# New orders for the loads and for every engine's queue in an eight-core graph network kernel

## The diff under test

The load order is made anew: the first `x` leads, then the columns, `wv_t` and `k2`; the bias rows follow `k1` and the second `x`; the masks come behind `wv`. At the start TensorE runs 13 products of zeros where it ran 4, and 3 of them before the first weighted product where there were 8 before the attention columns and 4 behind the first hops; `biases()` and `attention1()` move behind the first weighted product. GpSimd's `masks(n)` now waits for `bias_T` of the pair two before and stands ahead of `power(2, 1)`. The groups for scores, attention and values of the two graphs may now stand apart in TensorE's queue or have waits of their own. The queues of all engines are reordered throughout, and the PSUM banks are given out anew. No operation on data is added or dropped: the products of zeros are 16 in all before and after, but stand in other places. The middle of the diff, of the same kind, is left out.

```diff
--- before.py
+++ after.py
@@ -31,7 +31,7 @@
     BIG = 2.0 ** 127
     SCALE = float(DH) ** -0.5
     LA = 0.33
-    WARM_UP = 4
+    WARM_UP = 13
...
@@ -303,39 +303,39 @@
                 sp.wait_ge(*upto("x4_1", n))
                 sp.dma_start(pair_rows(out, n), x4[:, :, :]).then_inc(sem["out_done"], 16)
 
-            load_bias_rows()
+            load_x(1)
             load_columns()
-            load_weight("k1")
-            load_x(1)
             load_wv_t()
             load_weight("k2")
+            load_weight("k1")
+            load_x(2)
+            load_bias_rows()
+            load_adj(1)
+            load_weight("k0")
+            load_x(3)
             load_w1_t()
+            load_adj_t(1)
+            load_weight("g2")
+            load_weight("g1")
             load_weight("w1")
-            load_weight("k0")
-            load_x(2)
-            load_adj(1)
-            load_adj_t(1)
-            load_weight("g1")
-            load_x(3)
+            load_weight("g3")
+            load_weight("wq")
             load_adj(2)
-            load_weight("g2")
-            load_weight("wq")
-            load_weight("g3")
+            load_x(4)
             load_weight("wk")
-            load_x(4)
+            load_adj_t(2)
             load_adj(3)
+            load_adj(4)
+            load_adj_t(3)
             load_weight("wv")
+            load_masks()
+            load_adj(5)
+            load_x(5)
             load_weight("wout")
-            load_adj_t(2)
-            load_adj_t(3)
-            load_adj(4)
-            load_masks()
-            load_x(5)
-            load_adj(5)
+            load_x(6)
+            load_adj_t(4)
             load_adj(6)
-            load_x(6)
             load_adj(7)
-            load_adj_t(4)
...
@@ -344,8 +344,8 @@
             load_adj_t(6)
             load_adj_t(7)
             store(2)
+            load_adj_t(8)
             store(3)
-            load_adj_t(8)
             store(4)
             store(5)
             store(6)
@@ -372,6 +372,7 @@
 
                 for q in range(4):
                     again(gp, f"row_max{q}", n, 2)
+                again(gp, "bias_T", n, 2)
                 if n == 1:
...
@@ -420,84 +421,84 @@
             power(1, 1)
             power(0, 4)
             power(1, 2)
-            distance(1)
+            masks(1)
             power(2, 1)
-            x2_bias(1)
             power(1, 3)
             power(0, 5)
+            distance(1)
+            x2_bias(1)
             power(0, 6)
             power(1, 4)
             x2_bias(2)
             power(2, 2)
-            masks(1)
+            x3_bias(1)
+            power(3, 1)
+            x2_bias(3)
+            power(2, 3)
+            power(1, 5)
...
@@ -685,215 +686,215 @@
                 act.wait_ge(*upto(f"PV{g}", n))
                 copy(ot_hi[:, g, :, :], bank(f"PV{g}", n)).then_inc(sem[f"ot{g}_hi"], 1)
 
+            high_part("k2", D)
+            attention0_hi()
+            f_h0(1)
             high_part("k1", D)
-            attention0_hi()
-            high_part("k2", D)
-            f_h0(1)
-            high_part("w1", D)
-            attention1_hi()
-            high_part("k0", D)
             f_sup2(1)
             f_row_logit(1)
+            high_part("k0", D)
             f_exp0(1)
+            f_h0(2)
+            attention1_hi()
+            high_part("g2", D)
+            f_trans_T(1)
             high_part("g1", D)
-            f_trans_T(1)
-            f_h0(2)
             f_agg1(1)
-            high_part("g2", D)
+            high_part("w1", D)
             f_sup2(2)
             f_row_logit(2)
             f_exp0(2)
...
@@ -1189,351 +1190,351 @@
                 dve.scalar_tensor_tensor(x4[:, g, :], bank(f"W{g}", n)[:, 0:D], LA, x3_biased[:, g, :], ALU.mult, ALU.add)\
                     .then_inc(sem[f"x4_{g}"], 1)
 
+            f_stats0(1)
+            f_apply0(1)
+            attention_bias()
+            low_part("k2", D)
+            attention0_lo()
+            f_h0_lo(1)
+            f_stats0(2)
+            low_part("k1", D)
+            f_apply0(2)
             biases()
-            f_stats0(1)
-            low_part("k1", D)
-            f_apply0(1)
-            attention0_lo()
-            low_part("k2", D)
-            f_h0_lo(1)
-            attention_bias()
+            low_part("k0", D)
+            f_transition(1)
+            f_stats0(3)
+            f_h0_lo(2)
+            low_part("g2", D)
+            f_cap(1)
+            f_apply0(3)
+            low_part("g1", D)
             attention1_lo()
             low_part("w1", D)
-            low_part("k0", D)
-            f_stats0(2)
-            f_cap(1)
-            f_transition(1)
-            f_apply0(2)
-            f_stats0(3)
-            low_part("g1", D)
-            f_h0_lo(2)
-            f_apply0(3)
-            low_part("g2", D)
             f_hops(1)
             f_x1(1)
             f_stats1(1)
             f_transition(2)
             f_apply1(1)
             f_h0_lo(3)
...
@@ -1892,339 +1893,338 @@
             pe.wait_ge(sem["const_set"], 1)
             keep_clock(WARM_UP)
             pe.wait_ge(sem["const_set"], 3)
-            biases()
-            keep_clock(8)
+            attention_constant()
             attention0()
             f_transpose0(1)
-            attention_constant(bias_rows=1)
-            attention1()
-            f_hop2_hi(1, att0=1)
+            keep_clock(3)
+            f_hop2_hi(1)
             f_hop2_lo(1)
+            biases(c0=1, att0=1)
+            f_logits0(1)
+            f_transpose0(2)
             f_hop1(1)
-            f_logits0(1, att1_cols=1)
+            attention1(sup2=1)
+            f_trans_T(1, h0_lo=1)
             f_hop0(1, sup2=1)
-            keep_clock(4)
-            f_trans_T(1, h0_lo=1)
-            f_transpose0(2, bias_rows=1)
             f_agg1(1)
-            f_hop2_hi(2, sup2=1)
+            f_hop2_hi(2, h0_lo=2, bias_rows=1)
             f_agg0(1)
             f_hop2_lo(2)
-            f_logits0(2, h0_lo=2)
             f_transpose0(3, trans_T=1)
-            f_hop0(2, sup2=2)
-            f_hop1(2, sup2=2)
-            f_transpose1(1, trans=1)
+            f_logits0(2, trans=1)
+            f_hop1(2, agg1=1)
+            f_hop0(2, bias_rows=1)
             f_trans_T(2, trans=2)
-            f_hop2_hi(3, c0=1, x1=1)
+            f_transpose1(1, att1_cols=1)
             f_agg1(2)
+            f_hop2_hi(3, sup2=2, h0_lo=3)
             f_hop2_lo(3)
             f_agg0(2)
-            f_wh_hi(1, sup2=3, h1_lo=1)
-            f_transpose0(4, agg1=2)
-            f_logits0(3, h0_lo=3)
+            f_logits0(3, sup2=2)
+            f_wh_hi(1, agg1=2, sup2=3)
             f_wh_lo(1)
-            f_logits1(1, x1=2)
-            f_hop1(3, sup2=3)
-            f_trans_T(3, trans=3)
-            f_hop0(3, wh=1, wh_logits=1)
+            f_hop0(3, trans_T=2)
+            f_logits1(1, h1_lo=1)
+            f_transpose0(4, sup2=3)
+            f_hop1(3, x1=2)
+            f_trans_T(3, wh=1, wh_logits=1)
+            f_hop2_hi(4, x1=1, masked1=1)
             f_agg1(3)
-            f_attend1(1, h0_lo=4)
+            f_attend1(1, trans=3)
+            f_transpose1(2, agg1=3)
             f_agg0(3)
...
-            s_transpose_p(2, 7, exps1=7)
-            s_transpose_p(1, 7, exps3=7)
-            s_transpose_p(0, 7, k_01=8, k_23=8)
-            s_transpose_p(3, 7, exps0=7)
-            s_dots(0, 8, q=8, k_01=8, k_23=8, exps2=7)
-            s_dots(1, 8)
-            s_attend(0, 7, attn_T3=7, attn_T0=7)
-            s_attend(1, 7)
-            s_values(0, 8, attn_T1=7, attn_T2=7)
+            s_transpose_p(0, 7, exps1=7)
+            s_transpose_p(2, 7, h3_lo=8)
+            s_transpose_p(1, 7, exps2=7)
+            s_transpose_p(3, 7, q=8)
+            s_dots(0, 8, k_01=8, k_23=8, q=8)
+            s_dots(1, 8, attn_T0=7, k_01=8, k_23=8)
+            s_attend(0, 7, attn_T2=7)
+            s_attend(1, 7, attn_T1=7)
+            s_values(0, 8, attn_T3=7, exps3=7)
             s_values(1, 8)
-            s_project_hi(0, 7, exps0=8)
-            s_transpose_p(0, 8, exps1=8)
+            s_project_hi(0, 7, exps1=8)
+            s_transpose_p(0, 8, exps0=8)
+            s_transpose_p(1, 8, ot0_lo=7)
             s_project_lo(0, 7)
-            s_transpose_p(1, 8, ot1_lo=7)
-            s_project_hi(1, 7, exps2=8)
+            s_project_hi(1, 7, ot1_lo=7)
+            s_transpose_p(2, 8, attn_T1=8)
             s_project_lo(1, 7)
-            s_transpose_p(2, 8, exps3=8)
-            s_transpose_p(3, 8, ot0_lo=7)
-            s_attend(0, 8, attn_T1=8)
-            s_attend(1, 8, v=8)
+            s_transpose_p(3, 8, attn_T0=8)
+            s_attend(0, 8, exps3=8)
+            s_attend(1, 8, exps2=8)
             s_project_hi(0, 8, x4_1=7)
+            s_project_hi(1, 8, x4_0=7)
             s_project_lo(0, 8)
-            s_project_hi(1, 8, v=8)
             s_project_lo(1, 8)
 
 
```

(349 more changed lines are left out.)

609 lines of the change are left out of this document (272 added, 337 removed), and 44 rows, old and new, of the table BANK.

## The computation

```python
x, adj = (128, 128, 256), (128, 128, 128)      # 128 graphs of 128 nodes, float32
h = relu(layernorm(x));  x = x + L0(h, adj)
h = relu(layernorm(x));  x = x + L1(h, adj)
h = relu(layernorm(x));  x = x + L2(h, adj)
h = relu(layernorm(x));  x = x + L3(h, nodemask, adj, adj)

L0: e = leaky_relu(sj[:, None, :] + si[:, :, None] + ab)      # s = (X @ Wv + bv) @ aw
    T = A * exp(e) / row sums;  H = sum over k of (T^k X) @ Wk[k] + bk[k], k = 0, 1, 2;  relu(H)
L1: Wh = h @ W;  e = leaky_relu(Wh1 + Wh2^T);  softmax(where(A > 0.5, e, -9e15), axis=1) @ Wh;  elu
L2: three layers adj @ (x @ W) + b, with relu after the first two
L3: 8 heads of 64: softmax(q k^T * scale, masked) * 0.33 + 0.33 * adj + 0.33 * exp(-dist);
    (that @ v) @ W_out + b_out
```

## Where the time went without the edit

| | |
|---|---|
| time, median of 3 runs | 305.43 us (304.62 to 305.47) |
| profiled execution: its own time | 306.96 us |
| span of its slowest core (core 1) | 305.0 us; the eight spans lie between 301.3 and 305.0 |
| busy in the span | PE 296.2 (97%), PEld 274.2 (90%), DVE 237.9 (78%), ACT 193.5 (63%), POOL 88.2 (29%) |
| instructions | PE 2426, DVE 889, ACT 630, POOL 114 |
| chain that ended last | PE 87%, DMA 5%, DVE 4%, ACT 1%, issue 1% |
| loads | `x` 256 KB each, mean over the kernel 5.3 us from issue to landing; `k2`, `k1`, `w1` 256 KB each, 7.5 to 7.8; `mask_col` 11.5 |
| first load of `x` | issued at 2.75 us, fifth in the queue behind three bias rows, the columns and `k1`; its data took until 9.65 us |
| first `biases()` on PE | 3.13 to about 6.0 us |
| last product on PE | ends at 301.98 us, followed by the last VectorE operation (0.42 us) and the last store |

### Profiler output for the unedited kernel

The page is one execution under the profiler, slowest core; times in us unless marked ns, Lnnn a source line. Parts: engine busy times, 40 slices in busy tenths (PEclk is TensorE's granted clock), DMA queues, the critical chain, the costliest instruction groups (busy, mean ns, idle before and its releaser), DMA issues.

```text
span 305.0 us, 7287 instructions; the slowest of 8 cores (301.3 to 305.0 us)
## 1 busy us (share of the span) xinstructions
PE 296.2 (97%) x2426; PEld 274.2 (90%) x2426; DVE 237.9 (78%) x889; ACT 193.5 (63%) x630; POOL 88.2 (29%) x114
## 2 busy tenths in 40 slices
PE   8898989999999999999999999999999999999995
PEld 3696979898999999999999999999999999999895
DVE  1549999999997797799889745787897878547984
ACT  2235777477885697568368676584685796428671
POOL 1101112214363181023603420244350535122021
PEclk9999999999999999999999999999999999999999
DMA  4970652101120000010001000100010001010002
GB/s 91 273 239 3 184 91 55 52 3 40 31 53 3 2 18 2 0 56 0 19 0 38 1 2 0 46 9 2 3 35 2 2 0 35 2 38 0 2 0 73
DMA packets 14895, 11.49 MB, mean 38 GB/s; under 512 B 2949, under 2 KB 13962, under 8 KB 14858
## 3 DMA queue, kind: packets, MB, share of 16 engines
q1 hardware_dynamic: 14858, 11.03, 13.2%
HBM read 8.93 MB, written 2.10 MB: 36 GB/s over the span
## 4 chain that ended last, share of the span: by engine, by line
PE 87%; DMA 5%; DVE 4%; ACT 1%; issue 1%; SPq 1%; POOL 0%; DVEq 0%; ACTq 0%
PE ps L1560 78%; PE ps L1863 5%; PE ps L1574 3%; DMA area_a<-l_wqkv 2%; DMA x<-x 2%; DVE stats L958 1%; DVE hn L971 1%; PE ps L1731 1%; PE ps L1670 0%; PE ps L1692 0%; ACT ps L550 0%; DVE h_lo L982 0%; POOL rstd L365 0%; ACT wv_hi L509 0%; DVE edge L1030 0%
## 5 line engine op out<-in xcount | busy, mean ns | idle before, releaser
L679 ACT ACTIVATE area_a<-ps,row_max 128x128 f32<-128x128 f32 x128 | 45.6, 393 | 14.7 <-DVE row_max L1158 14.6
L365 POOL TENSOR_TENSOR rstd<-veps,expo 128x2 f32<-128x2 f32 x32 | 24.4, 765 | 81.6 <-DVE veps L966 81.4
L1158 DVE CUSTOM_DVE_ANT_0 ps<-penalty,ps 128x128 f32<-128x128 f32 x128 | 32.7, 324 | 3.9 <-PE ps L1560 3.8
L679 ACT ACTIVATION_READ_ACCUMULATOR area_a<-ps,row_max 128x1 f32 x128 | 29.7, 232 | 0.0
L407 POOL TENSOR_TENSOR area_a<-area_a,inv_exps 128x512 f32<-128x512 f32 x16 | 17.4, 1090 | 40.2 <-DVE inv_exps L1164 39.9
L1560 PE MATMUL ps<-k_lo,h_hi 128*128 128x256 f32 (+1 forms) x96 | 27.9, 300 | 0.0
L1560 PE MATMUL ps<-k_hi,h_hi 128*128 128x256 f32 (+1 forms) x96 | 27.2, 292 | 0.0
L403 POOL TENSOR_TENSOR x_biased<-x,bias_rows 128x512 f32<-128x512 f32 x8 | 10.5, 1318 | 55.8 <-DVE x L1189 55.5
L958 DVE BATCH_NORM_STATS2 stats<-x 128x6 f32<-128x256 f32 x64 | 23.9, 414 | 2.8 <-DMA x<-x 2.6
L1560 PE MATMUL ps<-k_hi,h_lo 128*128 128x256 f32 (+1 forms) x96 | 25.2, 307 | 0.0
L1175 DVE TENSOR_TENSOR area_b<-ps,bias_T 128x512 f32<-128x512 f32 x32 | 21.2, 685 | 3.7 <-PE ps L1863 3.6
(11 more groups left out here) (168 smaller groups left out, 945.6 us busy)
## 6 DMA issues: line engine op xcount, KB each, us to landing
x<-x SPq DMA_DIRECT2D x8, 256.0 KB, 5.3
out_x<-x SPq DMA_DIRECT2D x8, 256.0 KB, 2.2
area_a<-l_wqkv SPq DMA_DIRECT2D x3, 512.0 KB, 8.8
adj_ij<-adj SPq DMA_DIRECT2D x8, 128.0 KB, 4.3
adj_ji<-adj_t SPq DMA_DIRECT2D x8, 128.0 KB, 3.0
area_b<-l_wk SPq DMA_DIRECT2D x3, 256.0 KB, 7.5
area_c<-l_w SPq DMA_DIRECT2D x2, 256.0 KB, 7.1
area_c<-l_wout SPq DMA_DIRECT2D x1, 512.0 KB, 7.2
```

The lines of the kernel that those rows point to most:

```text
L365: gp.tensor_tensor(rstd[k][n % 2][:, :], veps[k][n % 2][:, :], expo[:, :], ALU.pow).then_inc(sem[f"rstd{k}"], 1)
L679: e = act.activation(half(exps, q)[:, i, :], bank(f"dots{q}", n)[:, i * N:(i + 1) * N], ACT.Exp, bias=half(row_max, q)[:, i:i + 1], scale= ...
L1158: last = dve.tensor_tensor_reduce(out=scores, in0=penalty[n % 2][:, q // 2, :], in1=scores, scale=1.0, scalar=CAP, op0=ALU.add, op1=ALU.mi ...
```

## Timing with the edit

Faster: a run takes 0.9% less time than it did.

The kernel after takes 302.88 us (median of 7 runs, 302.32 to 304.13), the kernel before 305.47 us in the same series (304.62 to 306.86). The ratio is 0.991, with a 95% interval of 0.9885 to 0.9935: faster by 2.6 us. Ratios leave out the runs in which one die was slower at a lower clock or which came out over 1.5% above the fastest of their kernel.

The account below looks back on a forecast made before the run. TensorE is busy without a gap from about 60 us, so the end is the start of its weighted work plus fixed work. Net 2.5 + 1.5 + 0.7, less 0.7, is about 4 us: 301.3 us, range 298.3 to 304.8.

Parts of the forecast that it names:

- The start, forecast at 5 us: Start of the kernel: with x loaded first, the first weighted product starts near 11 us instead of 15.91, 5 us earlier.
- The work moved behind the start, forecast at 2.5 us: Bias products and second attention columns move behind the first weighted product and take perhaps 2.5 us together there.
- The pace, forecast at 1.5 us: TensorE up to 20.5 us: 13 products of zeros bring the fast pace before the real work, up to 2.3, counted 1.5.
- The losses, forecast at 0.7 us by gaps where VectorE is full: 22 to 30 and 38 to 60 us: an earlier TensorE may meet new gaps that take back a microsecond, counted 0.7.
- the padding: Four products of zeros inside TensorE's work go, saving 0.5 to 0.9 us, counted 0.7.
- The strongest way to slower: GpSimd's masks(1) ahead of power(2, 1) starves TensorE 5 to 6 us between 38 and 60 us: 307 us; any slowdown 0.09.

## Afterwards

### Why the prediction was right in direction and range, and where its sum was off

The prediction forecast 301.3 us within 298.3 to 304.8, some 4 us faster; the change took 302.88, against 305.47 before, ratio 0.991 (0.9885 to 0.9935), 2.6 us faster.

**The main cause: an earlier start of TensorE's weighted work, at full clock.** From 60 to 290 us TensorE idles 0.2 us before and 0.6 after, so what is won at the start is kept. The first weighted product moved from 14.28 to 9.40 us and the last from 299.7 to 295.7, both means over the eight cores of one execution. With the start of the change alone (the head of the load order, the 13 and 3 products of zeros, the heads of ScalarE's, VectorE's and TensorE's queues), and all else as before, the ratio was 0.984 (0.978 to 0.991), beside 0.986 (0.980 to 0.992) for the whole change on the same chip. With the whole change but the first loads in the old order it was 1.007 (1.003 to 1.011). The new queues of the body, the mask loads and GpSimd's new order are not needed for the gain. That the queues at the head are is shown in part: with the first x alone moved to the head of the loads its statistics still waited behind the biases in VectorE's old queue, and the ratio was 1.004 (1.002 to 1.006). The whole new load order with the old queues was not run.

**The start, forecast at 5 us.** x was to be there near 5 us and came at 4.3; the first weighted product was to come near 11 and came at 9.3 on the slowest core. The step that failed in size is the path between them. The transposes came near 8 us as forecast (7.86), and 3 us more were allowed from there to the first weighted product, about what it takes in the kernel before (12.58 to 15.91), at the slow pace with the second attention columns in between. At the fast pace and without them it is 1.4 us (7.86 to 9.27). From slowest core to slowest core the start came 6.6 us earlier. But the slowest core of before, from which the forecast was read, had the latest start of its eight; on the mean the gain was 4.9 us, so the forecast 5 fits by luck, by two errors that cancelled. (The first x stood behind five loads, three bias rows, the columns and `k1`, and not behind four; nothing hangs on it.)

**The work moved behind the start, forecast at 2.5 us.** The bias products take about 1.5 us there (10.88 to 12.37) and the second attention columns 0.8 (16.60 to 17.41): 2.3 in all.

**The pace, forecast at 1.5 us.** Before, the mean core spent 3.8 us at the slow pace after its first weighted product, and after, 0.4: seven of eight cores spent none. The 3.4 us less are worth 1.7 us. The Trainium skill, in "TensorE: Matmul & The Clock Gate", section "What's actually happening", says that the throttled state (1.2 GHz) is the default and that activity releases it to 2.4 GHz. The traces agree: in the kernel before, with 4 products of zeros ahead, the full clock came between 8.6 and 20.7 us, and with 13 there and nothing else changed between 4.8 and 6.4. What the forecast lacked is that this pace can be lost again. Those 13 products alone gained nothing (ratio 1.0015, 0.9999 to 1.0032): two-column products and a wait of 1.25 us (on the slowest core) followed, and the clock was halved for 6.8 us from 11.6 to 13.2 us on, so that the weighted products began at the slow pace. With 4 products of zeros in place of 13 the kernel after was 1.1% slower (ratio 1.0019 against 0.991). In these kernels zeros and early data were worth their price only together.

**The losses, forecast at 0.7 us by gaps where VectorE is full.** That was the wrong place. TensorE's idle time from 38 to 60 us shrank, from 1.48 to 0.56 us, with VectorE busy 21.3 of 22. Another loss came instead. The rest of the change costs 1.1 us on a core at full clock: 299.1 us against 298.0 with the start alone. It does not lie in TensorE's gaps: from 22 us to the end, over the same number of products, TensorE was busy 272.8 us on core 4 with the whole change and 270.5 with the start alone.

**The sum, and why the time moved by less.** The terms as measured, 4.9 less 2.3, plus 1.7 and about 0.7 for the padding, less 1.1, make 3.9 us, and the last product moved by 4.0 on the mean. The 0.7 is an estimate: before, the four products of zeros inside the work spanned 22.62 to 23.66 us, partly in a wait that would have been there without them. The time moved by 2.6 us in this series. The forecast read its savings on an execution of 306.96 us and took them off a median of 305.43. The means over the cores have the same fault: the mean span fell by 3.5 us from the one profiled execution to the other, but by 3.0 over all runs (302.6 us in 31 later runs of the kernel before, and 299.6 in the first seven of the kernel after).

The time is that of the slowest core, and here the two kernels differ in kind but not in size. In each of the first seven runs of the kernel after, the slowest core was one with a mean granted clock of 0.986 to 0.994; such cores took 300.8 us (14 of 56), and those at 1.00 took 299.2 (42). In the 31 runs of the kernel before it was the other way: cores at 0.99 took 301.9 us and those at 1.00 took 303.1 (113 and 135). In its profiled execution the three cores with a half-clock stretch were the ones whose full clock came early, at 8.6 to 9.9 us. The slowest core stood 1.6 us above the mean of its run before and 1.7 after, so this is no loss that the change brought.

**The strongest way to slower did not happen.** It was that GpSimd's masks, moved ahead of the third norm's power, would hold it up while their column loads landed, for 307 us. On the slowest core they ran from 38.64 to 41.82 us, and that power started at 44.06, when VectorE had its input ready:

```profile
38.64 0.26 POOL L378 TENSOR_SCALAR mask_col<-mask_col_u 128x16 f32<-128x16 uint8 x1
...
41.41 0.41 POOL L385 TENSOR_SCALAR penalty<-both_in 128x256 f32<-128x256 f32 x1
44.06 0.72 POOL L365 TENSOR_TENSOR rstd<-veps,expo 128x2 f32<-128x2 f32 x1 [2.25 <-DVE veps L967]
```

**What stays open:** why TensorE's products take longer in the new body, and why the halved clock meets one core and not its neighbour.

### What to carry to other kernels

In a kernel whose main engine is full for the rest of its span, look at its first real instruction, on the mean of the cores and not on the slowest alone: here it moved by 4.9 us and the last one by 4.0. Move a load, the queue entries that stand ahead of its use, and the filler that keeps the clock as one change: here neither the 13 products of zeros alone nor the first x alone at the head of the loads gained anything in the old kernel (ratios 1.0015 and 1.0039), and the coupled start gained 1.6%. Then run the coupled part alone, since the reordering that came along with it cost 1.1 us a core. And read a saving off several executions: the one profiled here was 1.5 us above its median.

### What the runs showed of the hardware

The granted clock in the windows reads 1.00 also ahead of the first record that the trace has of it. In the kernel before, core 1 shows 1.00 from 15 to 22 us while its products of 256 columns started 0.21 us apart until 20.5, and 0.12 apart from 20.7 on:

```profile
20.13 0.41 PE L1560 MATMUL ps<-k_lo,h_hi 128*128 128x256 f32 x1
20.34 0.41 PE L1560 MATMUL ps<-k_hi,h_hi 128*128 128x256 f32 x1
...
20.74 0.28 PE L1560 MATMUL ps<-k_lo,h_hi 128*128 128x256 f32 x1
20.86 0.28 PE L1560 MATMUL ps<-k_hi,h_hi 128*128 128x256 f32 x1
```

The pace of like products tells what the column does not. The Trainium skill, in "TensorE: Matmul & The Clock Gate", section "Wait — 56ns, not 53.3ns?", puts start to start at the columns divided by 1.2 GHz cold, and by 2.4 GHz plus about 2.5 ns warm. Worked out from that, an estimate for 256 columns is 213 and 109 ns. The trace agrees for the first (0.21 us) and is some 10 ns above the second (0.12 us).

Whether a clock once full holds differed between kernels with the same 13 products of zeros. In the profiled executions it fell before 20 us on one of eight cores in the kernel after (on two in its second profile), on four with the start alone, and on all eight both with the zeros alone and with the first loads in the old order, the two in which TensorE waited on every core between the zeros and the weighted products (with the zeros alone 1.2 to 1.3 us on seven cores and 0.6 on the eighth, with the old order 1.7 to 3.7). A wait alone does not decide it: in the first profile of the kernel after, core 2 waited 1.4 us there and kept its clock, and core 3, which did not wait there, lost it at 13.2 us.
